# A decoder layer's first stage re-sliced and every engine's program reordered

**Trace summary.** The page is one execution under the profiler, slowest core; times in us unless marked ns, Lnnn a source line. Parts: engine busy times, 40 slices in busy tenths (PEclk is TensorE's granted clock), DMA queues, the critical chain, the costliest instruction groups (busy, mean ns, idle before and its releaser), DMA issues.

```text
span 114.3 us, 1808 instructions; the slowest of 8 cores (111.8 to 114.3 us)
## 1 busy us (share of the span) xinstructions
PE 100.3 (88%) x586; PEld 82.9 (73%) x586; DVE 84.0 (74%) x225; ACT 54.4 (48%) x95; POOL 60.8 (53%) x67
## 2 busy tenths in 40 slices
PE   2920799999999999999999999989999999499960
PEld 2910689999999999999877878648857548256740
DVE  0026993807798895399899979799884579999950
ACT  5002853528547272797447102669997205218200
POOL 4002005253983899995899999965500200958200
PEclk9995557999999999999999999999999999999999
DMA  2899999999974100000000000000000000000242
GB/s 60 91 148 349 260 251 321 322 331 254 274 254 178 43 0 0 0 0 6 0 0 3 3 0 6 0 0 3 0 0 0 0 0 0 0 0 6 92 184 92
DMA packets 3465, 10.08 MB, mean 88 GB/s; under 512 B 512, under 2 KB 512, under 8 KB 3200
## 3 DMA queue, kind: packets, MB, share of 16 engines
q1 hardware_dynamic: 3456, 9.97, 30.7%
HBM read 8.92 MB, written 1.05 MB: 87 GB/s over the span
## 4 chain that ended last, share of the span: by engine, by line
PE 52%; DVE 26%; DMA 7%; POOL 6%; issue 3%; ACT 2%; SPq 1%; DVEq 0%; POOLq 0%
DMA raw_a<-wf_dram 7%; PE tree L754 6%; PE bank L639 6%; PE bank L635 5%; PE bank L637 5%; PE tree L639 3%; PE tree L637 3%; PE tree L635 3%; PE bank L745 2%; DVE wf_lo L960 2%; DVE xn L953 2%; PE tree L705 2%; PE bank L801 2%; POOL small L267 2%; DVE r L1072 2%
## 5 line engine op out<-in xcount | busy, mean ns | idle before, releaser
L267 POOL TENSOR_TENSOR small<-small,minus_half 128x2 f32<-128x2 f32 x6 | 5.7, 951 | 15.4 <-DVE small L943 14.5
L929 DVE BATCH_NORM_STATS2 small<-x 128x6 f32<-128x512 f32 x8 | 5.2, 678 | 8.0 <-DMA x<-x_dram 8.0
L639 PE MATMUL bank<-x_lo,wf_hi 128*128 128x256 f32 x32 | 10.0, 312 | 0.2 <-DVE x_lo L984 0.2
L635 PE MATMUL bank<-x_hi,wf_hi 128*128 128x256 f32 x32 | 10.1, 317 | 0.0
L637 PE MATMUL bank<-x_hi,wf_lo 128*128 128x256 f32 x32 | 9.9, 308 | 0.0
L635 PE MATMUL tree<-x_hi,wc_hi 128*128 128x256 f32 x32 | 9.1, 285 | 0.0
L635 PE MATMUL bank<-x_hi,wr_hi 128*128 128x256 f32 x32 | 9.1, 285 | 0.0
L639 PE MATMUL bank<-x_lo,wr_hi 128*128 128x256 f32 x32 | 9.1, 283 | 0.0
L639 PE MATMUL tree<-x_lo,wc_hi 128*128 128x256 f32 x32 | 9.0, 282 | 0.0
L637 PE MATMUL tree<-x_hi,wc_lo 128*128 128x256 f32 x32 | 9.0, 281 | 0.0
L637 PE MATMUL bank<-x_hi,wr_lo 128*128 128x256 f32 x32 | 9.0, 280 | 0.0
(11 more groups left out here) (192 smaller groups left out, 333.2 us busy)
## 6 DMA issues: line engine op xcount, KB each, us to landing
x<-x_dram SPq DMA_DIRECT2D x4, 256.0 KB, 7.5
raw_a<-wf_dram SPq DMA_DIRECT2D x4, 256.0 KB, 8.8
raw_b<-wc_dram SPq DMA_DIRECT2D x2, 512.0 KB, 9.6
prob<-wr_dram SPq DMA_DIRECT2D x2, 512.0 KB, 12.6
ctx<-ctx_dram SPq DMA_DIRECT2D x2, 512.0 KB, 16.6
raw_a<-wo_dram SPq DMA_DIRECT2D x2, 512.0 KB, 17.3
raw_b<-wq_dram SPq DMA_DIRECT2D x1, 1024.0 KB, 16.2
lt<-lt_dram SPq DMA_DIRECT2D x1, 1024.0 KB, 18.3
```

The lines of the kernel that those rows point to most:

```text
L267: pool.tensor_tensor(B[b].rstd, B[b].ve, minus_half[:, :], ALU.pow).then_inc(done[b].rstd, 1)
L635: pe.matmul(out, w_hi[m][:, k, cut], B[b].x_hi[:, k, :], start=(k == 0), stop=False)
L639: mm = pe.matmul(out, w_hi[m][:, k, cut], B[b].x_lo[:, k, :], start=False, stop=(k == KT - 1))
L929: dve.bn_stats(B[b].raw[:, s, :], B[b].x[:, s, :]).then_inc(done[b].raw, 1)
```

**Starting point.**

| what | value |
|---|---|
| time, median of 3 runs | 116.83 us (116.04 to 117.76) |
| profiled execution: its own time, its span | 116.15 us, 114.3 us |
| spans of the eight cores | 111.8 to 114.3 us |
| TensorE busy | 100.3 us (88%) |
| VectorE busy | 84.0 us (74%) |
| ScalarE, GpSimd busy | 54.4 us, 60.8 us |
| chain that ended last: TensorE, VectorE, DMA, GpSimd | 52%, 26%, 7%, 6% |

**Computes.**

```python
def _L0_attn_ref(x, Wr, Wf, Wc, Wo, ln_scale):        # on the layer-normed x
    r = silu(x @ Wr); f = sigmoid(x @ Wf); c = silu(x @ Wc)
    def combine(a, b):
        fa, ca = a; fb, cb = b
        return (fa * fb, fb * ca + (1.0 - fb) * cb)
    _, h = jax.lax.associative_scan(combine, (f, c), axis=1)
    return r * rmsnorm(h, ln_scale) @ Wo

def _L0_xattn_ref(input1, input2, ...):               # input1: normed x, input2: context
    theta_x = einsum('ld,bdt->btl', theta_w, input2) + theta_b
    phi_x = einsum('ld,bdt->blt', phi_w, input1) + phi_b[:, None]
    p = softmax(einsum('btl,bls->bts', theta_x, phi_x), axis=-1)
    g_x = einsum('ld,bdt->btl', g_w, input1) + g_b
    t_x = einsum('bts,bsl->blt', p, g_x)
    h = relu(layernorm over (l, t) of t_x * ln_gamma + ln_beta)
    return einsum('ol,blt->bot', out_w, h) + out_b[None, :, None] + input2

def _L0_ffn_ref(x, weight, bias, ln_gamma, ln_beta):
    return einsum('bsi,oi->bso', layernorm(x) * ln_gamma + ln_beta, ternary(weight)) + bias

x = x + _L0_attn_ref(_layernorm(x), ...)
x = x + _L0_xattn_ref(_layernorm(x), ctx, ...)
x = x + _L0_ffn_ref(_layernorm(x), ...)
```

**Change tried.**

- The dummy matmuls become 24 at the start, and four more once both tiles of batch 0 have their variance.
- The two tiles of batch 0 are normed one by one (own epsilon, own power), ahead of the first `lo` of the weights F; its transposes go by tile, the splits of its transposed x in four parts rather than two.
- The forget gate of batch 0 goes by slices: all four blocks take slice 0, then slice 1, and so on, over four PSUM banks. Candidate 0 is sliced in the same way, blocks 0 and 2 ahead of 1 and 3, and batch 1 is transposed in the midst of it.
- Weights C are loaded ahead of batch 1's x, and F's quarters in order.
- The pair products of batch 0's forget factors go from GpSimd to VectorE.
- Scan, projections, attention and feed-forward compute what they did, in another order on each engine; batch 1's first scan steps are laid between batch 0's last.

```diff
-WARM = 12
+WARM, WARM_MORE = 24, 4
-            own_bank = [stack.enter_context(nc.psum_tensor(f"bank_{b}_{n}", [P, D], F32))[:, :] for n in range(2)]
+            gate_banks = stack.enter_context(nc.psum_tensor(f"bank_{b}", [P, KT, S], F32))
+            own_bank = [gate_banks[:, 2 * n:2 * n + 2, :].rearrange("p a n -> p (a n)") for n in range(2)]
+        XT_PARTS = (KT, 2)
+        turned_x = lambda b, part: bank(b, part) if b else bank(part // 2, part % 2)[:, 0:S]
+        spread_bank = lambda b, e: B[e // 2].gates[:, 2 * (e % 2), :]
             load_w(F, 0)
+            load_w(F, 1)
             load_w(F, 2)
-            load_w(F, 1)
             load_w(F, 3)
+            load_w(C, 0)
+            load_w(C, 1)
             load_x(1, 0)
             load_x(1, 1)
-            load_w(C, 0)
-            load_w(C, 1)
...
+            def rstd_first(s):
+                pool.wait_ge(done[0].ve, s + 1)
+                pool.tensor_tensor(B[0].rstd[:, s:s + 1], B[0].ve[:, s:s + 1], minus_half[:, 0:1], ALU.pow).then_inc(done[0].rstd, 1)
...
# GpSimd
             constants()
-            rstd(0, LN1)
+            rstd_first(0)
+            rstd_first(1)
             rstd(1, LN1)
-            forget_pairs(0, 0)
-            forget_pairs(0, 1)
             forget_blocks(0, 2)
+            w_low(R, 0)
             forget_blocks(0, 3)
+            w_low(R, 1)
...
# ScalarE
             w_high(F, 0)
-            w_high(F, 1)
-            w_high(F, 2)
-            w_high(F, 3)
             xt_high(0, 0)
             xt_high(0, 1)
+            w_high(F, 1)
+            xt_high(0, 2)
+            w_high(F, 2)
+            xt_high(0, 3)
+            w_high(F, 3)
             w_high(C, 0)
             w_high(C, 1)
...
# TensorE
+            def warm_up(count, rows):
+                if rows:
+                    pe.wait_ge(done[0].ve, rows)
+                for _ in range(count):
+                    pe.matmul(theta_bank(1)[:, 0:P], avg[:, :], avg[:, :], start=True, stop=True)
+            def transpose_first(s):
+                pe.wait_ge(done[0].norm, s + 1)
+                for k in range(KT):
+                    mm = pe.transpose(turned_x(0, k)[:, s * P:(s + 1) * P], B[0].xn[:, s, k * P:(k + 1) * P], ident[:, :])
+                    if s == ST - 1:
+                        mm.then_inc(done[0].xt_mm, 1)
+            def gate_slices(b, m, blocks, slices, out, mm_done):
+                if m == C and slices[0] == 0:
+                    pe.wait_ge(done[b].xt_lo, XT_PARTS[b])
+                for k in slices:
+                    pe.wait_ge(done[b].xt_hi, k * XT_PARTS[b] // KT + 1)
+                    pe.wait_ge(w_hi_done[m], k * CHUNKS[m] // KT + 1)
+                    for e in blocks:
+                        pe.matmul(out(b, e), w_hi[m][:, k, e * P:(e + 1) * P], B[b].x_hi[:, k, :],
+                                  start=(k == 0), stop=False)
+                    pe.wait_ge(w_lo_done[m], k * CHUNKS[m] // KT + 1)
+                    for e in blocks:
+                        pe.matmul(out(b, e), w_lo[m][:, k, e * P:(e + 1) * P], B[b].x_hi[:, k, :],
+                                  start=False, stop=False)
+                    pe.wait_ge(done[b].xt_lo, k * XT_PARTS[b] // KT + 1)
+                    for e in blocks:
+                        mm = pe.matmul(out(b, e), w_hi[m][:, k, e * P:(e + 1) * P], B[b].x_lo[:, k, :],
+                                       start=False, stop=(k == KT - 1))
+                        if k == KT - 1:
+                            mm.then_inc(mm_done, 1)
             def forget_gate(b, e):
+                pe.wait_ge(done[0].tanh_f, PAIRS)
-            warm_up()
-            transpose_x(0, 0)
-            transpose_x(0, 1)
-            forget_gate(0, 0)
-            forget_gate(0, 1)
-            forget_gate(0, 2)
-            forget_gate(0, 3)
-            candidate(0, 0)
-            candidate(0, 1)
-            transpose_x(1, 0)
-            transpose_x(1, 1)
-            candidate(0, 2)
-            candidate(0, 3)
+            warm_up(WARM, 0)
+            warm_up(WARM_MORE, ST)
+            transpose_first(0)
+            transpose_first(1)
+            gate_slices(0, F, range(KT), range(KT), spread_bank, done[0].f_mm)
+            gate_slices(0, C, (0, 2), range(KT), c_half, done[0].c_mm)
+            gate_slices(0, C, (1, 3), range(0, 2), c_half, done[0].c_mm)
+            transpose_second(0)
+            transpose_second(1)
+            gate_slices(0, C, (1, 3), range(2, KT), c_half, done[0].c_mm)
+            candidate(1, 0)
             forget_gate(1, 0)
             forget_gate(1, 1)
...
# VectorE
             stat(0, 0, LN1)
             mean_var(0, 0, LN1)
+            var_eps_first(0)
             stat(0, 1, LN1)
             mean_var(0, 1, LN1)
-            var_eps(0, LN1)
+            var_eps_first(1)
+            norm_first(0)
+            norm_first(1)
             w_low(F, 0)
-            norm(0, 0, LN1)
-            norm(0, 1, LN1)
+            xt_low(0, 0)
             w_low(F, 1)
+            xt_low(0, 1)
             w_low(F, 2)
+            xt_low(0, 2)
+            xt_low(0, 3)
             w_low(F, 3)
-            xt_low(0, 0)
-            xt_low(0, 1)
+            w_low(C, 0)
             stat(1, 0, LN1)
+            w_low(C, 1)
...
```

More of the change, by code:

```diff
@@ L33 @@
            "t_step t_aff relu out cx fin z_t z_hi z_lo feed").split()
-Batch = namedtuple("Batch", "x xn ctx ctx_hi ctx_lo t_f f ff tree r x_hi x_lo prob pt plain th_hi th_lo ph_hi ph_lo "
+Batch = namedtuple("Batch", "x xn ctx ctx_hi ctx_lo t_f f ff tree r x_hi x_lo gates prob pt plain th_hi th_lo ph_hi ph_lo "
                             "gx gt fz fin raw mv ve rstd m_ve m_rstd nmax rsum rinv t_raw t_mv t_s z_sum z_sq banks")
@@ L64, in build @@
     RSTD = {LN1: RSTD_LN1, LN2: RSTD_LN2, LN3: RSTD_LN3}
+    FIRST = (1, 0)
     assert BATCHES == 2 and ST == 2 and KT == 4 and S == 1 << LEVELS
@@ L122, in batch @@
             return Batch(
-                x=x, xn=xn, ctx=ctx, t_f=prob, f=halves[:, 0:KT, :], ff=ff, tree=tree_banks, r=r,
+                x=x, xn=xn, ctx=ctx, t_f=prob, f=halves[:, 0:KT, :], ff=ff, tree=tree_banks, gates=gate_banks, r=r,
                 x_hi=x_hi, x_lo=x_lo, ctx_hi=w_hi[F][:, ST * b:ST * b + ST, :],
@@ L146, in build @@
         bank = lambda b, n: B[b].banks[n]
-        turned_x = lambda b, half: bank(b, half)
+        XT_PARTS = (KT, 2)
+        turned_x = lambda b, part: bank(b, part) if b else bank(part // 2, part % 2)[:, 0:S]
         half_bank = lambda b, n, e: bank(b, n)[:, (e % 2) * S:(e % 2 + 1) * S]
         c_bank = lambda b, pair: bank(b, pair)
-        f_bank = lambda b, pair: bank(b, 2 + pair)
+        c_half = lambda b, e: half_bank(b, e // 2, e)
+        spread_bank = lambda b, e: B[e // 2].gates[:, 2 * (e % 2), :]
+        f_bank = lambda b, pair: B[pair].gates[:, 0::2, :] if b == 0 else B[b].gates[:, 2 * pair:2 * pair + 2, :]
         r_bank = lambda b, pair: bank(b, 2 + pair)
@@ L319, in forget_blocks @@
             def forget_blocks(b, l):
+                if (b, l) == (0, 2):
+                    pool.wait_ge(done[1].norm, ST)
                 pool.wait_ge(done[b].ff, PAIRS + l - 2)
@@ L364, in _ @@
             forget_blocks(0, 6)
+            beta_rows(0)
             forget_blocks(0, 7)
-            w_low(R, 0)
-            w_low(R, 1)
+            w_low(O, 0)
+            theta_weights_low()
+            w_low(O, 1)
             forget_pairs(1, 0)
@@ L370, in _ @@
             forget_blocks(1, 2)
+            ctx_low(0)
             forget_blocks(1, 3)
+            beta_rows(1)
             forget_blocks(1, 4)
@@ L374, in _ @@
             forget_blocks(1, 6)
[L375 to L381, removed]
             beta_rows(2)
             beta_rows(3)
+            forget_blocks(1, 7)
             sum_tiles(0)
             rh_low(0, 0)
+            ctx_low(1)
             rh_low(0, 1)
             m_rstd(0)
-            ctx_low(1)
             beta_low()
-            theta_low(0)
             sum_tiles(1)
             ctx_plus(0, 0)
-            ctx_plus(0, 1)
             rstd(0, LN2)
             m_rstd(1)
+            is_below(0)
+            theta_low(0)
+            rstd(1, LN2)
+            ctx_plus(1, 0)
             theta_low(1)
-            ctx_plus(1, 0)
-            is_below(0)
-            rstd(1, LN2)
+            is_below(1)
             ctx_plus(1, 1)
-            is_below(1)
+            ctx_plus(0, 1)
             is_below(2)
@@ L405, in _ @@
             t_rstd(1)
+            fin_sum(0, 0)
             rstd(0, LN3)
-            fin_sum(0, 0)
             fin_sum(0, 1)
             fin_sum(1, 0)
+            rstd(1, LN3)
             fin_sum(1, 1)
-            rstd(1, LN3)
         @block.scalar
@@ L430, in sum_abs, with xt_high @@
                 act.activation(flat(wq[:, :, :]), flat(raw_q[:, :, :]), ACT.Abs, accum_out=abs_sum).then_inc(abs_done, 1)
-            def xt_high(b, half):
-                act.wait_ge(done[b].xt_mm, half + 1)
```

(188 more changed lines are left out.)

26 lines of the change are left out of this document (11 added, 15 removed).

**Predicted.** TensorE was taken to work almost without a gap from about 14 us until the feed-forward. An earlier first gate 4.2, less 0.5 for batch 1's late x, plus 0.4 in the tail: about 4.1 us, hence 112.7 us, range 110.3 to 115.2.

**Outcome.** Change in run time: -5.7%.

| what | before | after |
|---|---|---|
| time, median of 4 runs | 116.72 us | 110.05 us (109.61 to 110.86) |
| ratio, with its 95% interval | | 0.943 (0.934 to 0.952) |
| spans of the eight cores in the profiled run, median | 113.35 us | 106.7 us |
| TensorE, VectorE, ScalarE, GpSimd busy | 100.3, 84.0, 54.4, 60.8 us | 100.5, 81.8, 53.5, 58.0 us |

The kernel became 5.7% faster, more than forecast. Ratios leave out the executions in which one die ran longer and at a lower clock than the other, or that lie over 1.5% above the fastest of their kernel. Apart from the dummies, whose time went from 4.4 to 8.7 us, TensorE runs 562 matmuls before and after.

The account below looks back on a forecast made before the run.

Parts of the forecast that it names:

- an earlier first gate at full clock: First forget gate of batch 0: starts near 12.2 us, not 14.91, ends near 17.9, about 4.2 us earlier.
- the late x of batch 1: Batch 1's x, loaded behind C: lands near 18.9 us, normed near 22.6, transposes due near 22.2; costs half a microsecond.
- The granted clock: First gates on TensorE: 21 matmuls at 0.50 took 4.90 us for 2.5 of work; full clock expected with more dummies.
- The step that failed: TensorE from about 14 us to the feed-forward: almost no gap, so the first gate's gain should reach the end.
- half of one wait: Tail of the kernel: the new order may save half of TensorE's 0.7 us wait for the relu, counted as 0.4.

**Why the prediction had the start about right and the new orders too small.**

The forecast was 112.7 us, from 110.3 to 115.2; measured were 110.05 us, 0.943 of the time before (0.934 to 0.952). The main cause of the outcome is two parts of like size that add: an earlier first gate at full clock, and new orders of the work behind it on every engine. The new start alone took 0.976 of the time before, the new orders behind an unchanged start took 0.975. The forecast gave 3.7 us to the first part and 0.4 to the second. Measured, by the median of the cores' spans, were 3.55 and 3.1: 1.8 in the middle and 1.45 in the last stage, less 0.15 lost in between.

- **The start came out as sized, in part by luck.** Forecast were 4.2 us from an earlier first gate at full clock, less 0.5 for the late x of batch 1: 3.7. By the median of the cores the first gate starts 1.55 us earlier and takes 5.9 us in place of 7.95, 3.6 in all and not 4.2; the 0.5 us was not lost by the median, and the read gates start 3.55 us earlier. The two misses cancel. With the start alone changed the span lost the same 3.55 us. The granted clock told the gain of the gate ahead of time: 0.50 over the first 21 matmuls before, 1.00 there after, and 44 matmuls started in the same 4.9 us.
- **The stall on batch 1's x came on some cores.** Half a microsecond was taken off for it on the path that all cores share. From the candidate of batch 0 to the read gates took 18.25 us before and 18.3 after by the median, but 19.2 on the slowest core. There the x landed at 18.55 us (forecast 18.9) and was normed at 23.65 (forecast 22.6), and TensorE lost 1.05 us, twice the forecast. Between the slowest core before and the slowest after, the start gave 3.05 us.
- **The step that failed: that TensorE, working almost without a gap from 14 us on, had nothing to gain in the middle.** Nothing was forecast there, and 1.8 us went between the read gates and the first attention product (42.8 to 41.0). With the new orders alone, behind the old start, 1.85 us went there; with the new start alone, none. The chain of waits of the kernel before had said that the middle did not hang on TensorE's work alone: from 46 to 74 us it ran not through TensorE but, after a microsecond on ScalarE, through VectorE and GpSimd. TensorE's list showed only waits of 0.3 and 0.5 us there, and yet that chain set when phi of batch 1 could start. A part of it, from the power of batch 0's norm to that phi, in the kernel before (start, length, what):

```profile
65.95 0.71 POOL small L267
66.66 0.66 POOL small L299
67.32 1.09 POOL wr_lo L295
68.42 0.38 issue
68.80 1.27 POOL ctx L329
70.06 1.55 POOL gt L341
...
71.72 1.26 POOL small L267
...
73.00 1.51 DVE xn L953
...
74.65 0.67 PE tree L705
```

 GpSimd works through a split, a sum and a comparison (wr_lo, ctx, gt) before it comes to the power that phi of batch 1 hangs on. In the changed kernel that chain is gone: on its slowest core, core 5, the chain lies on TensorE alone from 23.7 to 88 us. Which of the moved calls brought this was not tried one by one.
- **The last stage was mis-sized.** Forecast was half of one wait, 0.4 us; the stretch from the attention's output projection to the end lost 1.45 us (21.7 to 20.25). With the old order of this stage put back into the changed kernel the stretch took 21.8 us and the whole 0.962 of the time before. Both listed waits of TensorE there, 0.7 us for the relu and 0.8 for the rounded z, had gone, and shorter ones of 0.3 and 0.2 had come; the forecast counted half of the first and nothing of the second.
- **What removed the waits is the set of orders, not one list.** With the new start and TensorE's new order alone the kernel took 1.053 of the time before, with the new orders of the other three engines alone 1.038. In the second, TensorE stood 3.1 us at the sum of squares of batch 0, with its last read gate, which lacked nothing, queued behind. The Trainium skill, PSUM — Partial Sum Buffer, section Engine vs sequencer instructions, says that ScalarE, VectorE and GpSimd take their queues strictly first in, first out, and that matmuls start in program order. The trace of that run agrees for the matmuls, with those 3.1 us.
- **Where the gain of the orders lies, and what stays open.** The listed waits of TensorE account for 1.8 of the 3.25 us that the orders gave (0.3 and 0.5 in the middle, 0.7 and 0.8 at the end, less 0.3 and 0.2 new). The list counts from the modelled end of a matmul; from start to start the losses are larger. On core 7 the same 247 matmuls from the read gates to the first attention product take 42.85 us before and 40.98 after. Of these 1.87 us, intervals between starts place about 1.8: 0.5 ahead of theta of batch 1, 0.65 ahead of phi of batch 1 and 0.2 within it, 0.25 around the sum of squares of batch 0, 0.2 in the score products of batch 1. From the first output projection to the last matmul they place 1.3 of 1.5 us: 0.95 and 0.85 at the two waits, 0.3 at two transposes of z, less 0.5 and 0.3 at the two new ones. Some 0.3 us is not assigned to a place. How much of the start is the clock's was not measured as a total: with only twelve dummies, as before, and none later, the times scattered, and only single cores could be read. On a late core the first gate then took 8.1 us, the first three of them at a clock of 0.50, against 5.9 at 1.00 in the changed kernel.

**What to carry to other kernels.**

Where a profile shows an engine busy nearly all the time, look at the chain of waits of the same stretch: if it runs through other engines, the busy engine is only just being fed, and a new order of all the engines can be worth as much as a faster start. The size of a wait is better read from start to start of the work around it than from the list. The orders of engines that wait for each other are one design: here they gained as a set (0.975), and either half of it, put behind the new start, made the kernel slower than it had been (1.053, 1.038). Dummy work that keeps the clock up pays on the cores whose data come late and costs on those whose data come early; as the time is the slowest core's, the late ones count.

**What the runs showed of the hardware that was not expected.**

- The clock can fall after work has resumed. With the other engines' orders alone, TensorE waited 3.1 us to 48.60 us on core 0, and ran about a microsecond at full rate (starts 0.12 us apart). Then it fell to half rate (0.21 us apart, granted clock 0.50 from 50 to 53 us), until some 53.5 us:

```profile
49.63 0.28 PE L663 MATMUL bank<-x_hi,wr_lo 128*128 128x256 f32 x1
49.75 0.28 PE L665 MATMUL bank<-x_lo,wr_hi 128*128 128x256 f32 x1
...
50.23 0.42 PE L665 MATMUL bank<-x_lo,wr_hi 128*128 128x256 f32 x1
50.45 0.42 PE L661 MATMUL bank<-x_hi,wr_hi 128*128 128x256 f32 x1
```

- The cores get their first data at quite different times. In the profiled execution with twelve dummies only, the second tile of batch 0's x landed between 5.85 and 9.15 us, the first gate started between 9.5 and 13.0 us on the eight cores, and spans ran from 104.6 to 110.5 us. The changed kernel, in its profiled execution, starts its transposes at 9.8 us at the earliest, behind its dummies, and that gate between 11.0 and 12.3 us and has spans of 106.2 to 108.1 us: its best core is slower by 1.6 us, its worst faster by 2.4. The time of the kernel is that of the worst.
